# Wide scans over both directions in a Mamba mixer, and the second expert layer once per image for its chosen expert

## The diff under test

- A scan takes both directions of a piece in one instruction, over 608 or 912 columns of PSUM that cross a bank boundary; the product by C on GpSimd likewise. `a` and `h` are laid out piece by piece.
- dt·u for the second and third chunks of channels is multiplied in the channel layout on GpSimd and then turned, where u and dt were turned apart and multiplied after. B is turned from the finished projection, not computed from u again.
- u·D is written into PSUM by ScalarE (`skip`) instead of a matmul with a diagonal; the residual of `mo` too. ScalarE takes two copies of C that VectorE had. One part of C is not filled twice. The gate of the first two chunks and all three output products come after the last scan.
- The gate is computed for each image on all partitions. VectorE loads the number of the chosen expert into a register for each image and copies that expert's second layer weights (1152 columns) to `w2_of`. It adds up the hidden values of the three experts times 0 or 1 into `picked`, so the second layer is done once, with 64 columns of weights for each image. The bias b2 is added on VectorE to h2, which TensorE has placed anew at rows 0 and 64. The output leaves in two transfers.

The core of the diff, with the added code of the paths named above; the code that goes is in the listing of the kernel before.

```diff
...
-C_PARTS = [(6, 0, 3), (7, 3, 3), (6, 6, 2), (2, 6, 2)]
+C_PARTS = [(6, 0, 0, 3), (7, 0, 3, 3), (5, STOK, 6, 2)]
...
-FILL = {"loads": 10, "x1": 1, "ln1": 8, "xT": 2, "xfb": 2, "softplus": 2, "duT": 1, "ln2": 11, "t2T": 1}
-B_EARLY = 6
+FILL = {"loads": 10, "x1": 1, "ln1": 8, "xT": 2, "xfb": 2, "proj": 3, "softplus": 1, "ln2": 11, "t2T": 1}
...
+            def step(c):
+                mm(DT[c], lhsT=wdt_s[:, c * 128:(c + 1) * 128], rhs=proj[:, 0:STOK],
...
+            def b_back():
                 for i in range(GROUP):
                     for r in range(2):
-                        col = (at * GROUP + i) * 128
-                        last = mm(P[bank][64 * r:64 * r + 64, col:col + 128],
-                                  lhsT=src[:, c, (r * GROUP + i) * LEN:][:, 0:64], rhs=ident, start=True, stop=True)
-                return last
+                        last = mm(BT[64 * r:64 * r + 64, i * STATE:(i + 1) * STATE],
+                                  lhsT=proj[0:2 * STATE, (r * GROUP + i) * LEN:][:, 0:64], rhs=ident[0:2 * STATE, STATE:2 * STATE],
...
             project(0)
-            back(UT_BANK[0], 0, u, 0).then_inc(s["uT_full"], 1)
-            pe.wait_ge(s["sz_made"], 1)
-            b_back(0)
+            back(UT, u[:, 0]).then_inc(s["uT_full"], 1)
             project(1)
-            b_back(1)
             project(2)
-            b_back(2)
-            back(UT_BANK[1], 0, u, 1)
+            keep_clock("proj", 7)
...
+                if n >= 2:
+                    pe.wait_ge(s["h_made"], n - 1)
+                if g0 + m > B_EARLY:
...
+                size = m * TOK
+                for j in range(2):
+                    for q in range(GROUP):
+                        for r in range(2):
+                            for i in range(HALVES):
+                                dst = b_both(n)[64 * i:64 * i + 64, (2 * r + j) * size:(2 * r + j + 1) * size]
+                                seq = slice(64 * r, 64 * r + LEN)
+                                last = mm(dst.rearrange("p (g t) -> p g t", g=m)[:, :, q * LEN:(q + 1) * LEN],
...
-            def open_y(c):
-                mm(Y[c], lhsT=diagD[:, c], rhs=u[:, c, 0:STOK], start=(c != 1), stop=False, skip_group_check=True)
...
+            pe.wait_ge(s["c_made1"], 1)
+            pe.wait_ge(s["du_made"], 1)
+            for c in range(1, CHUNKS):
+                last = back(DUT[:, (c - 1) * GROUP * 128:c * GROUP * 128], du[:, c - 1])
...
             scan_in(1)
...
             scan_in(2)
...
             dup_dt(1)
             scan_in(3)
+            pe.wait_ge(s["a_made"], LAST[0] + 1)
+            fuse_out(2)
+            dup_dt(2)
+            scan_in(4)
+            pe.wait_ge(s["skip_made"], 2)
+            sum_states(0, 0, 2)
             sum_states(1, 0, 2)
-            open_y(2)
-            scan_in(4)
+            scan_in(5)
             sum_states(2, 0, 2)
...
+            scan_in(6)
+            scan_in(7)
+            sum_states(3, 0, 2)
+            sum_states(4, 0, 2)
+            scan_in(8)
+            sum_states(5, 0, 2)
             pe.wait_ge(s["a_made"], LAST[1] + 1)
-            fuse_out(0)
...
+            pe.wait_ge(s["skip_made"], 3)
             sum_states(6, 0, 2)
-            out_proj(0)
-            out_proj(1)
-            pe.wait_ge(s["h_made"], 2 * (NP - 1))
-            for g in range(C_PARTS[3][2]):
-                fill_c(3, g)
             sum_states(7, 0, 2)
             sum_states(8, 0, 1)
             sum_states(8, 1, 1)
...
+            pe.wait_ge(s["mo_open"], 1)
+            for c in range(CHUNKS):
+                last = out_proj(c)
+            last.then_inc(s["mo_full"], 1)
...
             keep_clock("ln2", 3)
+            pe.wait_ge(s["h2_made"], 1)
+            for i in range(GROUP):
+                last = mm(PLACED[SIDE * i:SIDE * (i + 1)], lhsT=ident[0:TOK, i * LEN:i * LEN + SIDE], rhs=h2[:],
+                          start=True, stop=True)
...
+                    if (e, f) == (0, FH):
+                        pe.wait_ge(s["sum_made"], 1)
+                        for i in range(GROUP):
+                            for k in range(2):
+                                image = k * GROUP + i
+                                gate = mm(LOGITS[:, i * EXPERTS:(i + 1) * EXPERTS],
+                                          lhsT=t2sum[:, image:image + 1].broadcast_to([HALF, 128]), rhs=wg_s[:, k],
+                                          start=(k == 0), stop=(k == 1))
...
-                    last = mm(DOWN[e], lhsT=hid[:, e * FPE + f], rhs=w2_s[:, e * FPE + f], start=False, stop=(f == FPE - 1))
-                last.then_inc(s["dn_full"], 1)
+            for i in range(FH):
+                if i:
+                    pe.wait_ge(s["hid_made"], i + 1)
+                up_top(EXPERTS - 1, i)
+                up_top(EXPERTS - 1, FH + i)
+                up_rest(EXPERTS - 1, i).then_inc(s["up_full"], 1)
+            pe.wait_ge(s["w2_picked"], GROUP)
+            pe.wait_ge(s["base_made"], 1)
+            for i in range(FH):
+                pe.wait_ge(s["picked_made"], (EXPERTS + i) * GROUP)
+                for f in (i, FH + i):
+                    for side in range(GROUP):
+                        last = mm(DOWN[SIDE * side:SIDE * (side + 1)], lhsT=picked[:, f, side],
+                                  rhs=w2_of[:, side, f * DIM:(f + 1) * DIM], start=(f == 0), stop=(f == FPE - 1))
+            last.then_inc(s["dn_full"], 1)
...
-            for c in range(CHUNKS):
-                A(diagD[:, c], ident, ACT.Identity, scale=s128[:, C_D + c:C_D + c + 1]).then_inc(s["diagD_made"], 1)
...
+            def skip(c):
+                A(Y[c], u[:, c, 0:STOK], ACT.Copy, scale=s128[:, C_D + c:C_D + c + 1]).then_inc(s["skip_made"], 1)
...
+            soft_log(0, 1, 1)
+            keep_wf(0)
+            soft_log(1, 2, 2)
+            keep_c(1)
+            keep_c(0)
             act.wait_ge(s["a_neg"], 1)
             act.wait_ge(s["a_zeroed"], 1)
-            for n in range(NP):
+            decays(0)
+            decays(1)
+            decays(2)
+            keep_c(2)
+            decays(3)
+            act.wait_ge(s["c_made0"], 1)
+            skip(0)
+            skip(1)
+            for n in range(4, NP):
...
+            skip(2)
...
+            act.wait_ge(s["wf1_made"], 1)
+            act.wait_ge(s["xin_b_made"], 1)
+            A(mo, xin_b[:], ACT.Copy).then_inc(s["mo_open"], 1)
             inverse_root(2, mv2, rstd2)
...
+            diagonals(V, BT, 0, B_FIRST).then_inc(s["diag_first"], 1)
...
+            soft_positive(1, 2).then_inc(s["sp_r_later"], 1)
+            dve.wait_ge(s["sp_r_later"], 1)
+            then(V.tensor_tensor(sp_r[:, 1:], sp_r[:, 1:], sp_e[:, 1:], ALU.add))
+            dve.wait_ge(s["sp_l_made"], 2)
+            V.tensor_tensor(dt[:, 1:, 0:STOK], sp_r[:, 1:], sp_l[:, 1:], ALU.add).then_inc(s["dt_later"], 1)
+            dve.wait_ge(s["dtT_full"], 1)
+            dve.wait_ge(s["uT_made"], 1)
+            V.tensor_tensor(duT[:, 0].rearrange("p q n -> p (q n)"), DTT, uT[:].rearrange("p q n -> p (q n)"), ALU.mult)\
+                .then_inc(s["duT_made"], 1)
+            diagonals(V, BT, B_FIRST, B_EARLY).then_inc(s["diag_early"], 1)
...
+            def scan(n):
...
+                V.tensor_tensor_scan(piece(h, n), piece(a, n), b_both(n), 0.0, ALU.mult, ALU.add).then_inc(s["h_made"], 1)
...
+            scan(0)
+            dve.wait_ge(s["du_full"], 1)
+            V.tensor_copy(duT[:, 1:].rearrange("p c q n -> p (c q n)"), DUT).then_inc(s["duT_later"], 1)
...
+                scan(n)
+            gate_y(0, 2, LAST[1])
...
+            then(V.reduce_max(gmax[:], logits, AX.X))
+            V.tensor_tensor(below[:], logits, each(gmax), ALU.subtract).then_inc(s["gate_in"], 1)
+            then(V.tensor_tensor(is_top[:], logits, each(gmax), ALU.is_equal))
+            then(V.tensor_scalar(not0[:], is_top[:, :, 0], 1.0, None, ALU.subtract))
+            V.scalar_tensor_tensor(expert[:], is_top[:, :, 1], 2.0, not0[:], ALU.subtract, ALU.mult).then_inc(s["expert_made"], 1)
+            then(V.scalar_tensor_tensor(chosen[:], is_top[:, :, 1], 2.0, not0[:], ALU.subtract, ALU.mult))
+            dve.wait_ge(s["numbers_made"], EXPERTS)
+            V.tensor_tensor(of_image[:], numbers[:].rearrange("p (o e) -> p o e", o=1).broadcast_to([128, GROUP, EXPERTS]),
+                            each(chosen), ALU.is_equal).then_inc(s["of_image_made"], 1)
+            dve.wait_ge(s["expert_made"], 1)
+            dve.wait_ge(ld["w2"], 16)
+            w2_flat = w2_s[:].rearrange("p f n -> p (f n)")
+            for i in range(GROUP):
+                picks = V.value_load(expert[0:1, i:i + 1], min_val=0, max_val=EXPERTS - 1)
+                V.tensor_copy(w2_of[:, i], w2_flat[:, bass.ds(picks * (FPE * DIM), FPE * DIM)]).then_inc(s["w2_picked"], 1)
...
+            then(V.reduce_sum(gsum[:], e_score[:], AX.X))
+            then(V.reduce_max(gtop[:], e_score[:], AX.X))
+            then(V.reciprocal(grec[:], gsum[:]))
```

(124 more changed lines are left out.)

370 lines of the change are left out of this document (157 added, 213 removed).

## The program it belongs to

```python
h = concat(cls_tok, concat(class_token, patches @ W.T + b) + pos_embedding)     # (16, 38, 192)
def mamba(x):                                    # run forwards, and on the flipped other half
    xc, z = split(x @ in_w.T)                    # 384 channels each
    u = silu(conv4(xc) + conv_b)
    dtx, B, C = split(u @ xproj_w.T, [12, 28])   # 12, 16, 16
    dt = softplus(dtx @ dt_w.T + dt_b)
    h_t = exp(dt_t * A) * h_(t-1) + dt_t * B_t * u_t      # A = -exp(A_log), 16 states per channel
    y = (h_t * C_t).sum(states) + u * D
    return (y * silu(z)) @ out_w.T
xf, xb = split(layernorm(h) @ bm_in_w.T + bm_in_b)
mo = (mamba(xf) + flip(mamba(flip(xb)))) @ bm_out_w.T + bm_out_b
h = h + layernorm(mo + layernorm(h)) * ln_g + ln_b
t = layernorm(h)                                 # x below
scores = softmax(mean(t, tokens) @ Wg.T)         # per image, 3 experts
sel = top1(scores)
y_e = gelu(t @ W1[e] + b1[e]) @ W2[e] + b2[e]    # 192 -> 768 -> 192, e = 0, 1, 2
out = h + scores[sel] * y_sel
```

## The kernel as it stood

| | before |
|---|---|
| median of three runs | 73.03 us (72.84 to 73.47) |
| the profiled execution's own time | 73.05 us |
| its span, slowest core (all cores 70.0 to 71.3) | 71.3 us |
| TensorE matmul busy | 66.4 us, 93%, 793 instructions |
| TensorE weight load busy | 49.1 us, 69% |
| VectorE busy | 35.1 us, 49%, 78 instructions |
| ScalarE busy | 32.6 us, 46%, 101 instructions |
| GpSimd busy | 22.8 us, 32%, 32 instructions |
| granted TensorE clock, slowest core | 1.000 |
| chain that ended last, by engine | PE 76%, DMA 10%, DVE 5%, ACT 2% |

### One profiled run, no edit

One profiled execution on the slowest core, in us unless ns is written; L12 is line 12 of the kernel. 1 busy time (PEld: TensorE's weight loads), 2 busy tenths in 40 slices (PEclk: granted clock), 3 DMA queues, 4 the chain that ended last, 5 costly groups with the idle time before them and its releaser, 6 DMA issues.

```text
span 71.3 us, 1899 instructions; the slowest of 8 cores (70.0 to 71.3 us)
## 1 busy us (share of the span) xinstructions
PE 66.4 (93%) x793; PEld 49.1 (69%) x793; DVE 35.1 (49%) x78; ACT 32.6 (46%) x101; POOL 22.8 (32%) x32
## 2 busy tenths in 40 slices
PE   5999898999999999999999999997999999999930
PEld 2336543798786688877877777876437999799910
DVE  1000034339486779998995869822554272002220
ACT  2400039755939199749989801000220099650000
POOL 5000001000530918789999896810000000000000
PEclk9999999999999999999999999999999999999999
DMA  0797999999997200000000000000000000000001
GB/s 4 181 241 171 266 243 229 282 261 356 466 397 272 109 17 5 0 0 9 0 5 9 0 0 9 0 0 0 0 0 0 0 9 0 0 0 0 0 0 33
DMA packets 1450, 6.37 MB, mean 89 GB/s; under 512 B 178, under 2 KB 566, under 8 KB 1186
## 3 DMA queue, kind: packets, MB, share of 16 engines
q1 hardware_dynamic: 1392, 6.21, 29.5%
q10 hardware_dynamic: 50, 0.04, 0.5%
HBM read 6.19 MB, written 0.06 MB: 88 GB/s over the span
## 4 chain that ended last, share of the span: by engine, by line
PE 76%; DMA 10%; DVE 5%; ACT 2%; issue 2%; SPq 1%; DVEq 0%; ACTq 0%
PE P L347 11%; PE P L360 10%; DMA xw_s<-in_xw 10%; PE P L497 8%; PE P L475 6%; PE P L240 5%; PE P L276 5%; PE P L329 4%; PE P L488 3%; PE P L372 3%; PE P L305 3%; PE P L199 3%; PE P L231 2%; PE P L321 2%; PE P L208 2%; PE P L366 2%
## 5 line engine op out<-in xcount | busy, mean ns | idle before, releaser
L829 POOL TENSOR_TENSOR h<-h,C_s 128x456 f32<-128x456 f32 (+1 forms) x17 | 17.7, 1063 | 3.8 <-DVE h L706 3.6
L706 DVE TENSOR_TENSOR_SCAN h<-a,P 128x456 f32<-128x456 f32 (+1 forms) x18 | 16.8, 982 | 2.2 <-ACT a L584 1.5
L584 ACT ACTIVATE a<-P,Aneg 128x148 f32<-128x148 f32 x48 | 13.8, 430 | 3.0 <-PE P L321 3.0
L199 PE MATMUL P<-zeros 128*128 128x512 bf16 x38 | 11.9, 448 | 0.9 <-POOL zeros L793 0.9
L347 PE MATMUL P<-diagB,duT 38*64 38x114 f32 (+1 forms) x288 | 8.3, 253 | 0.0
L199 PEld LDWEIGHTS P<-zeros 128*128 128x128 bf16 x38 | 3.9, 112 | 5.9 <-issue 3.1
L360 PE MATMUL P<-h,s 128*64 128x152 f32 (+1 forms) x104 | 8.0, 291 | 0.0
L347 PEld LDWEIGHTS P<-diagB,duT 38*64 38x64 f32 x288 | 6.6, 132 | 1.8 <-issue 1.8
L508 ACT ACTIVATE rstd<-mv,eps 76x1 f32<-76x1 f32 x3 | 0.9, 295 | 15.0 <-DVE mv L631 15.0
L360 PEld LDWEIGHTS P<-h,s 128*64 128x64 f32 x104 | 5.9, 136 | 1.5 <-issue 1.1
L497 PE MATMUL P<-w_s,hid 128*76 128x192 f32 x36 | 6.1, 328 | 0.0
(11 more groups left out here) (114 smaller groups left out, 81.6 us busy)
## 6 DMA issues: line engine op xcount, KB each, us to landing
w_s<-in_w SPq DMA_DIRECT2D x2, 1728.0 KB, 17.6
xw_s<-in_xw SPq DMA_DIRECT2D x2, 402.0 KB, 5.6
wmin_s<-in_w_min SPq DMA_DIRECT2D x1, 576.0 KB, 10.1
fuse_s<-in_w_fuse SPq DMA_DIRECT2D x1, 432.0 KB, 10.8
win_s<-in_w_in SPq DMA_DIRECT2D x1, 291.8 KB, 8.2
wide_s<-in_wide SPq DMA_DIRECT2D x1, 171.0 KB
s<-in_consts SPq DMA_DIRECT2D x1, 139.0 KB, 7.4
wxp_s<-in_w_xp SPq DMA_DIRECT2D x1, 114.0 KB, 10.7
```

What stands on the lines that cost most here:

```text
L199: mm(P[bank][:, 0:BANK], lhsT=zeros[:].broadcast_to([128, 128]), rhs=zeros[:].broadcast_to([128, BANK]), start=True, stop=True)
L584: last = A(a[:, :, t, :, 1:], src[:, :, :, 1:], ACT.Exp, scale=Aneg[:, t:t + 1])
L706: V.tensor_tensor_scan(h[:, r, t0:t0 + m].rearrange("p t k -> p (t k)"), a[:, r, t0:t0 + m].rearrange("p t q l -> p (t q l)"), b_bank(n, r ...
L829: G.tensor_tensor(part, part, C_s[:, r, g0:g0 + m].rearrange("p g (o k) -> p g o k", o=1) .broadcast_to([128, m, 2, TOK]), ALU.mult).then_ ...
```

## Measured

The kernel now needs 1.9% more time.

The changed kernel takes 74.51 us, the median of four runs (74.38 to 74.67), against 73.16 us (72.84 to 73.47) for the kernel before beside it: a ratio of 1.019, with a 95% interval of 1.011 to 1.028. It is slower by about 2%, and the prediction was 68.2 us.

What follows compares the result with a forecast made beforehand. The prediction took TensorE and, as closely, VectorE's scans to pace the mixer, and least surely a long VectorE chain in the experts. 73.0 - 2.8 (mixer) - 2.0 (experts) = 68.2 us, range 65.8 to 70.9.

Steps and rivals of the forecast that it cites:

- 36 matmul instructions in 6.07 us, now 24 of them: Experts, second layer on TensorE: fewer matmul instructions after the first layer; TensorE alone would give 4 us.
- The 2.8 us forecast for the mixer: Mixer: less work on TensorE, VectorE and GpSimd was to save 2.8 us at the mixer's end.
- 3 was forecast: Mixer, VectorE: the scans were to end near 43 us instead of 46.
- the coarser pieces: Mixer's end: a whole piece's product by C and three output products follow the last scan, returning some of the saving.
- 4 us of work were to be taken: Mixer, TensorE: loses the second turning of u, repeated B and C and diagonal matmuls, an estimated 4 us.
- The 2.0 us forecast for the experts: Expert stage: end at 66.8 us against 68.9, so 2 us saved; the term trusted least.
- the register loads: Experts, VectorE's chain: two register loads at 0.3 to 0.8 us each, with no row for one.
- the copies of 1152 columns: Experts, VectorE's chain: two copies, about 0.7 us each.
- The last pick: Experts, VectorE: last pick near 65.5 us, then 0.8 us of matmuls and 0.4 us for the sum.
- the last 8 of 24 second-layer instructions: Experts, TensorE: only these 8 were to stand behind the last hidden values.
- The forecast's way to be slower: VectorE register loads of 3 us or more, full-cost copies, starved scans: adds 5 us, about 74 us; slower given 0.04.

## Looking back

### Why the prediction was wrong

**The main cause.** The changed kernel loses TensorE's granted clock. In the profiled run it falls, 2.6 to 5.0 us behind the second layer norm, from 1.0 to 0.5 (2.4 to 1.2 GHz) on all 8 cores, and the expert stage then takes 19.4 us on the slowest core. On a core that kept full clock, in a run of the changed kernel with three matmuls on zeros behind the gate, the same stage took 13.7 us. The difference, 5.7 us, is nearly the whole miss of 6.3 us: 74.5 less 5.7 is 68.8 us, an estimate, against the predicted 68.2. With the clock held by matmuls on zeros (seven in TensorE's two new waits before the experts, ten in the expert stage) the kernel took 70.5 us, 0.956 of the kernel before, although these fills cost TensorE time themselves.

**The step that failed** is that the expert stage was summed with durations read at full clock (36 matmul instructions in 6.07 us, now 24 of them; a first layer of 7 us), with no term for the clock itself. The changed stage is shorter in work and thinner in kind. The old gate had four near-empty instructions in 0.38 us; the new one, which gives each image's scores to all 128 partitions, has eight of 3 columns in 1.00 us. It stands among first-layer matmuls of 76 columns behind 128 columns of weights, six of them behind the transposes where the old gate stood behind twelve, and a new wait of 0.56 us comes ahead of it. The old second layer's 192-column matmuls began 8.7 us behind the layer norm's output, the new ones 11.0 us behind it at full clock, behind VectorE's picks.

**What shows that the gate does it.** With only the gate repeated four times, the kernel before went from 73.1 to 80.6 us: 7 of 8 cores of the profiled run fell, with no gap on TensorE at that place. The changed kernel loses the clock early on 28 of 32 cores, counted over four executions. Filling its two waits of 1.0 and 0.56 us left 25 of 32 (73.9 us), and the second alone 22; leaving half of the gate out on top left 2 of 16. Three matmuls on zeros behind the whole gate, with the waits as they were, left 10 of 32; these are dense work, so that run alone would not tell the gate from another thin part of the stretch, but with the other two it does. So near-empty matmuls lose the clock as idle time does (a wait of 1.7 us in the old kernel did it on all cores), and here the gate is the larger part. In the profiled run with the fill behind the gate, the two early falls came before the fills began or within 0.2 us of it, so a fill at that place comes too late for them. What the other part is stays open: with both waits filled, the fill behind the gate and seven fills later in the stage no core of 32 fell early, but no run has these waits and the gate answered and nothing else, and none moves the gate back behind twelve instructions.

The Trainium skill, "TensorE: Matmul & The Clock Gate", section "What's actually happening", says that the gate passes either half or all of the pulses and follows how busy the array has been; the traces agree, with levels of 0.50 and 1.00 and nothing between but in slices that hold a change. Here the profile's busy row stood at 9 tenths when the clock fell and for as long as TensorE worked behind it, so that row is not the busyness that counts.

**Why a few cores are enough.** The time is that of the slowest of 8 cores. In the run with the gate's fill alone two cores ended at 66.2 and 66.9 us, and two at 73.3 and 73.5; the kernel took 75.7 us. A clock that is kept on most cores, 22 of 32 there, brings nothing.

**The 2.8 us forecast for the mixer came true as a sum.** The second layer norm's output is ready at 49.1 to 50.5 us on the cores, where it was 52.4 to 53.7: by the medians of the 8 cores, 50.0 for 52.9, so 2.9 us. Its parts missed a little, in opposite directions: the scans end 3.5 us earlier (medians of the cores, 45.2 and 41.7; 3 was forecast), and the coarser pieces give back 0.6 us behind them (0.2). What paces the mixer was not foreseen: GpSimd's products by C run 14.7 us without a gap and end 2 us behind the last scan, and TensorE, from which 4 us of work were to be taken, waits 0.8 us for a scan and 1.0 us for a product. So the agreement is in part luck: what was saved on TensorE was not what the mixer waited for.

**The 2.0 us forecast for the experts was nearly right, at full clock.** On the core that kept it 15.3 us became 13.7, so 1.6 saved. VectorE stood 0.9 us for the register loads, all of it ahead of the first copy (0.3 to 0.8 for each of two was put in); the copies of 1152 columns took 0.76 each (0.7 was put in, with no row behind it). The last pick ended 11.7 us behind the layer norm's output, where the forecast had 11.8 (65.5 less 53.7 on the time line of the kernel before). One part missed: the prediction had only the last 8 of 24 second-layer instructions behind the last hidden values, but all 24 began only at 60.7 us, 0.9 us after TensorE had run out of work, behind the first of the third expert's picks. From the last pick to the last sum took 1.9 us instead of 1.2.

**The forecast's way to be slower was not what happened.** It had register loads of 3 us each and starved scans, and about 74 us. The time is close to that, and the reason is another: neither happened.

### What to carry to other kernels

Before taking TensorE work out of a stage, ask what is left there: a stage of matmuls with few columns behind wide weights may keep its clock only thanks to the dense work around it, and a sum of durations read at full clock doesn't show it. Repeat a suspect stretch in the old kernel, or take some of its fill away, and look at the granted clock of every core; here one edited line of that kind cost 7.5 and 9.4 us. Where near-empty matmuls can't be avoided, put dense ones around them, in the waits ahead too and not only behind, and no more than hold the clock. Ten fills in the expert stage held it on 32 of 32 cores and gave 70.5 us; sixteen lost it on 2 of 32, gave 71.3 and 71.5 us in the two executions without such a core, and made the stage 15.3 us long for 14.1.

### What the runs showed that was not expected

- The clock falls while TensorE is 100% busy by the profile. A stretch of 1.2 us with 16 matmul instructions of 3 columns did it in the old kernel, on 7 of 8 cores.
- Once down, it stays down through thin work: on six cores of the changed kernel it came back 15.3 to 19.6 us behind the layer norm, over 10 us after its fall and never before the second layer's 192-column matmuls had begun, though TensorE had had no gap; on the other two it did not come back.
- The moment of the fall differs by core for the same program, 2.6 to 5.0 us behind the layer norm in the changed kernel, and with it whether a core falls at all: with the gate's fill alone the eight cores ended between 66.2 and 73.5 us. So one profiled execution is a thin count: 0 of 8 in the kernel with 16 fills was 2 of 32 over all its executions.
- One wait of 1.7 us in the old kernel costs 9.4 us (73.1 to 82.5); a wait of 0.4 us that it has anyway, 4 us ahead of that point, goes with a kept clock.
- Two loads of a register from SBUF on VectorE left it idle for 0.9 us in all, and a copy of 1152 f32 columns between SBUF tensors 0.76 us, 0.66 ns a column, where the scan takes 2.1.
